# Result rows sent home by indexed transfers, experts' numbers read four pairs at a time, latent attention one step earlier

## The diff under test

Three things change. First, the experts' results are written by GpSimd with two indexed transfers a pair straight to rows ordered by token and choice (`home_rows`), and the second half of the attention loads a block's 8 rows a token with one plain transfer. For this each scattered row carries 9 words more (its token's 8 slots and a base), 272 words instead of 256, from which VectorE works out the home row of every slot, five small operations a pair; there are four result buffers instead of two, and part of `qz` holds buffers in the experts stage. Rows of unused slots go to spare rows at the end. Second, ScalarE reads the two expert numbers of a pair as one word, four pairs at a time at the head of its loop, and issues the loads of the pairs, while SyncE, and no longer GpSimd, refills the weight ring. Third, the latent attention's scores, maximum, exponential, turn and values each move up one step in the block.

```diff
-XS, YS = 4, 2
+XS, YS = 4, 4
+ROW = 272
+META = K + 1
+HOME = T * K + 2 * YS * P
...
-        slot8 = sb("slot8", [P, NB, K])
+        meta = sb("meta", [P, NB, META])
+        slot8 = meta[:, :, 0:K]
+        row_at = sb("row_at", [P, YS, 2])
+        own_slot = sb("own_slot", [P, 2, 2])
+        nth_slot = sb("nth_slot", [P, K])
+        row_nth = sb("row_nth", [P, 2])
+        row_idx = sb("row_idx", [P, YS, 2], U32)
...
-        xs = pr_mem[:, 0:XS * 2 * D].rearrange("p (j a d) -> p j a d", j=XS, a=2)
-        ys = sm_mem[:, 0:YS * 2 * D].rearrange("p (j a d) -> p j a d", j=YS, a=2)
-        xsT = sm_mem[:, YS * 2 * D:(YS + 2) * 2 * D].rearrange("p (j a c t) -> p j a c t", j=2, a=2, c=DC)
+        more_mem = qz[:].rearrange("p c u h t -> p (c u h t)")
+        xs = [m.rearrange("p (a d) -> p a d", a=2) for m in
+              [pr_mem[:, n * 2 * ROW:(n + 1) * 2 * ROW] for n in range(XS - 1)] + [more_mem[:, 0:2 * ROW]]]
+        ys = [m.rearrange("p (a d) -> p a d", a=2) for m in
+              [sm_mem[:, n * 2 * D:(n + 1) * 2 * D] for n in range(2)] +
+              [more_mem[:, 4 * D + n * 2 * D:4 * D + (n + 1) * 2 * D] for n in range(2)]]
+        xsT = sm_mem[:, 4 * D:8 * D].rearrange("p (j a c t) -> p j a c t", j=2, a=2, c=DC)
...
-        slot_rows = nc.dram_tensor("slot_rows", (SLOTS + E * P, D), F32, kind="Internal").ap()
-        slot_outs = nc.dram_tensor("slot_outs", (SLOTS, D), F32, kind="Internal").ap()
+        slot_rows = nc.dram_tensor("slot_rows", (SLOTS + E * P, ROW), F32, kind="Internal").ap()
+        home_rows = nc.dram_tensor("home_rows", (HOME, D), F32, kind="Internal").ap()
         xn_tiles = nc.dram_tensor("xn_tiles", (NB, P, D), F32, kind="Internal").ap()
         slot_pairs = slot_rows[0:SLOTS, :].rearrange("(u a p) d -> u p a d", a=2, p=P)
-        out_pairs = slot_outs.rearrange("(u a p) d -> u p a d", a=2, p=P)
+        home = home_rows[0:T * K, :].rearrange("(t p k) d -> t p k d", p=P, k=K)
...
-                sp.dma_start(x_out_st[:, j, :], xn_tiles[2 * i + j]).then_inc(scatter_in[j], 16)
+                sp.dma_start(x_out_st[:, j, 0:D], xn_tiles[2 * i + j]).then_inc(scatter_in[j], 16)
+                at = meta[:, bass.ds(2 * i + j, 1), :].rearrange("p a n -> p (a n)")
+                with nc.allow_non_contiguous_dma("9 words a row"):
+                    sp.dma_start(x_out_st[:, j, D:D + META], at).then_inc(scatter_in[j], 16)
...
-            def load_pair(j, g, first):
-                u = g * XS + j
-                if not first:
-                    sp.wait_ge(xs_turned, u - XS + 1)
-                sp.dma_start(xs[:, j, :, :], slot_pairs[u]).then_inc(xs_in[j], 16)
-
-            def store_pair(j, u):
-                sp.wait_ge(y_kept, u + 1)
-                sp.dma_start(out_pairs[u], ys[:, j % YS, :, :]).then_inc(y_out[j % YS], 16)
...
+            def load_expert(j, e):
+                end = sp.value_load(ends_row[0:1, bass.ds(e - RING, 1)], min_val=1, max_val=PAIRS + 1)
+                sp.wait_ge(pairs_done, end)
+                r = e % RING
+                sp.dma_start(ring_gu[:, r, :, 0:F], rows(A["L0_ffn_We_gate"][e])).then_inc(weights_in[j], 16)
+                sp.dma_start(ring_gu[:, r, :, F:2 * F], rows(A["L0_ffn_We_up"][e])).then_inc(weights_in[j], 16)
+                sp.dma_start(ring_d[:, r, :], A["L0_ffn_We_down"][e]).then_inc(weights_in[j], 16)
...
+            def load_rows(j, t):
+                sp.dma_start(rows_in[:, j, :, :], home[t]).then_inc(rows_ready[j], 16)
+
+            def announce_rows(j, g):
+                sp.wait_ge(rows_ready[j], 16 * (g + 1))
+                sp.sem_inc(rows_landed, 1)
+
+            def store_block(t):
+                sp.wait_ge(combined, t + 1)
+                sp.wait_ge(acc_done, t + 1)
+                sp.dma_start(yt[:, t, :], x_all[:, t, :]).then_inc(stored, 16)
+
+            for j in range(ROWS):
+                load_rows(j, j)
+            for j in range(ROWS):
+                announce_rows(j, 0)
+            with sp.Fori(1, NB // ROWS) as g:
+                for j in range(ROWS):
+                    sp.wait_ge(combined, (g - 1) * ROWS + j + 1)
+                    load_rows(j, g * ROWS + j)
+                    store_block((g - 1) * ROWS + j)
+                    announce_rows(j, g)
+            for j in range(ROWS):
+                store_block(NB - ROWS + j)
...
-            def gather(j, g, first=False, last=False):
...
-                    pool.indirect_dma_start(rows_in[:, j, k, :], None, slot_outs,
-                                            bass.IndirectOffsetOnAxis(ap=idx_st[:, j, k:k + 1], axis=0)
...
+            def send_home(j, u):
+                pool.wait_ge(y_kept, u + 1)
+                pool.sem_inc(blocks_begun, 1)
+                for a in range(2):
+                    pool.indirect_dma_start(home_rows, bass.IndirectOffsetOnAxis(ap=row_idx[:, j, a:a + 1], axis=0),
+                                            ys[j][:, a, :], None).then_inc(y_out[j], 16)
+
+            with pool.Fori(0, PAIRS // YS) as g:
+                for j in range(YS):
+                    send_home(j, g * YS + j)
...
+                    if s == 6 and live:
+                        latent_turn(i)
                     if s == 7 and live:
-                        latent_turn(i)
+                        latent_values(i)
                     if s == 0 and tail:
                         latent_out_turn(i - 1)
                     if s == 0 and tail and last_tail:
@@ -912,12 +905,10 @@
                         values(i - 1, s + NPAIR - 3, nth - 1)
                     if s >= 3 and live:
                         values(i, s - 3, nth)
-                    if s == 4 and live:
+                    if s == 3 and live:
                         latent_scores(i, nth)
                     if s == 5 and live and ahead:
                         project_qk(i + 1, 2)
-                    if s == 7 and live:
-                        latent_values(i)
...
-                    if s == 6 and live:
+                    if s == 5 and live:
                         latent_exp(i, nth)
                     if s < 2 and tail:
                         keep_prT(i - 1, s + NPAIR - 2, nth - 1)
                     if s >= 2 and live:
                         keep_prT(i, s - 2, nth)
-                    if s == 7 and live:
+                    if s == 6 and live:
                         keep_lprT(i)
...
+            def experts_of(u):
+                word = act.value_load(pair_row[0:1, bass.ds(u, 1)], min_val=0, max_val=E * E - 1)
+                return word % E, word // E
+
+            def keep_weights(j, u, experts, first):
                 if not first:
                     act.wait_ge(gu_ready, u - 1)
-                for a in range(2):
-                    e = act.value_load(expert_row[0:1, bass.ds(2 * u + a, 1)], min_val=0, max_val=E - 1)
+                for a, e in enumerate(experts):
                     act.wait_ge(experts_ready, e + 1)
                     last = nc.scalar.copy(wt[j % 2][:, a, :, :], ring_gu[:, e % RING, :, :])
                 last.then_inc(wt_ready, 1)
 
-            def step(j, g, nth, final):
+            def load_pair(j, u):
+                act.dma_start(xs[j], slot_pairs[u]).then_inc(xs_in[j], 16)
+
+            def step(j, g, nth, final, named, ahead=True):
                 u = g * XS + j
                 if not final:
-                    keep_weights((j + 1) % XS, u + 1, nth == 0)
+                    keep_weights((j + 1) % XS, u + 1, named[j], nth == 0)
                 silu(j, u, nth < 2)
                 if not final:
                     keep_tiles((j + 1) % XS, u + 1, nth == 0)
+                if ahead and nth > 0:
+                    act.wait_ge(row_meta, u)
+                    load_pair((j + XS - 1) % XS, u + XS - 1)
...
+                    named = [experts_of(g * XS + j + 1) for j in range(XS)]
                     for j in range(XS):
-                        step(j, g, MANY, False)
+                        step(j, g, MANY, False, named)
...
             act.wait_ge(cleared, 16 * (E // ZROWS))
+            for j in range(2):
+                act.wait_ge(scattered[j], 16 * K * (NB // 2))
...
-                    if s == 5 and live:
+                    if s == 4 and live:
                         latent_max(i, blk)
...
-            def keep_y(j, u, turn, first):
+            def keep_y(j, u, turn):
                 dve.wait_ge(pairs_done, u + 2)
-                if not first:
-                    dve.wait_ge(y_out[j % YS], 16 * turn)
-                v.tensor_copy(ys[:, j % YS, :, :].rearrange("p a d -> p (a d)"), (psM, psO)[j % 2][:]).then_inc(y_kept, 1)
+                if not (isinstance(turn, int) and turn == 0):
+                    dve.wait_ge(y_out[j], 32 * turn)
+                v.tensor_copy(ys[j].rearrange("p a d -> p (a d)"), (psM, psO)[j % 2][:]).then_inc(y_kept, 1)
+
+            def keep_meta(j, u, turn):
+                if not (isinstance(u, int) and u == 0):
```

(125 more changed lines are left out.)

6 lines of the change are left out of this document (removed).

## What the kernel has to compute

```python
xn = _layernorm(x, axis=-1)
local = _local_attention(heads(q), heads(k), heads(v))
lattn = jax.nn.softmax(lscores, axis=-1)
lat_out = jnp.einsum('bhsl,bhld->bhsd', lattn, rv)
mixed = gate * local + (1.0 - gate) * remote_h
...
tidx, tw = _gate(x, gate_w, gate_bias)
w_dense = jnp.zeros((T, E), tw.dtype).at[jnp.arange(T)[:, None], tidx].add(tw)
def body(acc, ws):
    wg, wu, wdn, cw = ws
    hmid = jax.nn.silu(x @ wg) * (x @ wu)
    return (acc + cw[:, None] * (hmid @ wdn), None)
...
x = x + attention(xn) + ffn(xn)
```

## Where the time went without the edit

| what | value |
|---|---|
| time, median of 3 runs | 1552.17 us (1544.11 to 1554.71) |
| the profiled execution's own time, and its span | 1566.45 us, 1564.9 us |
| busy: PE, PEld, DVE, ACT, POOL | 86%, 78%, 54%, 58%, 46% |
| chain that ended last: PE, issue, DVE, unknown queue, ACT | 76%, 7%, 6%, 5%, 3% |
| attention, first half (165 to 575 us): PE busy, clock | 345.37 of 410 us, 0.90 |
| experts (578 to 1100 us): PE busy, clock | 515.44 of 522 us, 0.99 |
| attention, second half (1100 to 1565 us): PE busy, clock | 383.86 of 465 us, 0.90 |

### Its profile

The page is one execution under the profiler, slowest core; times in us unless marked ns, Lnnn a source line. Parts: engine busy times, 40 slices in busy tenths (PEclk is TensorE's granted clock), DMA queues, the critical chain, the costliest instruction groups (busy, mean ns, idle before and its releaser), DMA issues.

```text
span 1564.9 us, 38388 instructions
## 1 busy us (share of the span) xinstructions
PE 1349.8 (86%) x9265; PEld 1227.1 (78%) x9267; DVE 847.4 (54%) x3412; ACT 912.1 (58%) x2383; POOL 721.9 (46%) x868
## 2 busy tenths in 40 slices
PE   3946878789889889999999999999779798887986
PEld 3936777678788779898889898989678687776876
DVE  6763444444445434444444444433456777667777
ACT  2314556565555566666666666666445565555654
POOL 7525666666666602223222223100566666666662
PEclk9767989988988989999999999999988989899988
DMA  7134443342222216767777767655233223232331
GB/s 224 48 152 168 138 151 134 127 158 84 91 87 91 87 45 193 214 211 222 220 214 213 220 203 223 201 161 158 85 88 86 86 80 91 80 87 84 89 87 50
DMA packets 151276, 212.47 MB, mean 136 GB/s; under 512 B 20929, under 2 KB 126146, under 8 KB 150210
## 3 DMA queue, kind: packets, MB, share of 16 engines
q1 hardware_dynamic: 117442, 114.41, 23.5%
q0 software_dynamic: 33792, 97.56, 19.7%
HBM read 111.24 MB, written 100.66 MB: 135 GB/s over the span
## 4 chain that ended last, share of the span: by engine, by line
PE 76%; issue 7%; DVE 6%; another core or an unknown queue 5%; ACT 3%; SPq 2%; DVEq 0%; DMA 0%; ACTq 0%
PE psS L960 19%; PE psS L833 10%; PE psT L847 5%; PE psT L944 5%; PE psO L969 4%; PE psM L969 4%; PE psQ L780 3%; PE psV L820 2%; PE psV L791 2%; PE psT L861 2%; PE psQ L801 2%; PE psT L860 2%; PE psT L859 1%; PE psO L861 1%
## 5 line engine op out<-in xcount | busy, mean ns | idle before, releaser
L658 POOL DMA_INDIRECT shared_mem<-slot_outs,idx_st x256 | 275.3, 1075 | 153.2 <-issue 79.2
L960 PEld LDWEIGHTS psS<-sm,wt 128*128 128x128 f32 x2560 | 299.5, 193 | 40.7 <-ACT sm L1220 37.4
L599 POOL DMA_INDIRECT slot_rows<-x_out_st,idx_st x256 | 259.2, 1013 | 156.4 <-issue 58.4
L960 PE MATMUL psS<-sm,wt 128*128 128x128 f32 x2560 | 325.8, 281 | 3.3 <-ACT sm L1220 1.3
L833 PE MATMUL psS<-kT,qz 128*128 128x192 f32 x1024 | 248.0, 367 | 22.6 <-issue 11.9
L1235 ACT COPY wt<-shared_mem 128x512 f32 x320 | 197.9, 618 | 101.7 <-issue 99.3
L1134 ACT COPY prT<-psT 128x384 f32<-128x384 f32 x256 | 121.9, 476 | 222.5 <-remote 144.3
L1126 ACT ACTIVATE pr<-sm,nmax 128x192 f32<-128x192 f32 x512 | 205.1, 449 | 35.9 <-issue 17.1
L847 PE MATMUL psT<-ident,pr 128*128 128x128 f32 x768 | 141.3, 297 | 71.1 <-ACT prT L1134 56.5
L833 PEld LDWEIGHTS psS<-kT,qz 128*128 128x128 f32 x1024 | 181.3, 209 | 23.8 <-issue 19.3
L567 POOL DMA_DIRECT2D shared_mem<-in_L_ffn_We_gate x56 | 39.4, 704 | 334.4 <-PE psM L969 181.7
(11 more groups left out here) (266 smaller groups left out, 2465.6 us busy)
## 6 DMA issues: line engine op xcount, KB each, us to landing
pr<-slot_rows SPq DMA_DIRECT2D x160, 256.0 KB, 3.1
slot_outs<-sm SPq DMA_DIRECT2D x160, 256.0 KB, 2.4
slot_rows<-wt SPq DMA_DIRECT2D x16, 512.0 KB
shared_mem<-in_L_ffn_We_gate POOLq DMA_DIRECT2D x56, 128.0 KB, 3.6
shared_mem<-in_L_ffn_We_up POOLq DMA_DIRECT2D x56, 128.0 KB, 3.8
shared_mem<-in_L_ffn_We_down POOLq DMA_DIRECT2D x56, 128.0 KB, 3.8
x_all<-in_L_attn_x SPq DMA_DIRECT2D x4, 1024.0 KB, 9.7
xn_tiles<-sm SPq DMA_DIRECT2D x32, 128.0 KB, 1.7
```

Source lines behind the costliest of these rows:

```text
L599: pool.indirect_dma_start(slot_rows, bass.IndirectOffsetOnAxis(ap=idx_st[:, j, k:k + 1], axis=0), x_out_st[:, j % 2, :], None).then_inc(sc ...
L658: pool.indirect_dma_start(rows_in[:, j, k, :], None, slot_outs, bass.IndirectOffsetOnAxis(ap=idx_st[:, j, k:k + 1], axis=0)).then_inc(rows ...
L960: last = mm(psS[:, j % 2, (2 * a + n) * P:(2 * a + n + 1) * P], wt[j % 2][:, a, c, n * F:(n + 1) * F], xsT[:, j % 2, a, c, :], start=(c == ...
```

## A guess before measuring

TensorE was taken to set the experts' pace at 3.24 us a pair, with the gain in the attention: 26 us (latent steps) and 9 us (stalls) less 10 us, 25 us faster, so 1528 us, range 1485 to 1572.

## On the chip

The kernel now needs 2.7% more time.

The changed kernel took 1595.26 us (median of 3 runs, 1586.39 to 1596.88) beside 1552.17 us: a ratio of 1.0274 with a 95% interval of 1.0191 to 1.0357, slower, where 1528 us was forecast. The profiled execution's span grew from 1564.9 to 1593.5 us, 28.6 us where the medians differ by 43.1, as the profiled execution of the kernel before was 14 us above its median.

A forecast was written before the change was run, and what follows sets the result against it.

The forecast's parts named there:

- GpSimd keeps up with two indexed transfers a pair: Experts: two indexed transfers take GpSimd 2.77 us of a pair's 3.24 us, so it keeps up, with little to spare.
- The strongest case that the prediction made for a slower kernel: Experts: GpSimd takes 3.5 us a pair, 160 pairs lose 42 us, time near 1569 us; slower by over 1% 0.21.
- standstills in each block of the attention: Second half of attention: without the gathers' indexed traffic, a tenth of 5.4 us of stalls over 16 blocks returns, 9 us.
- were never what VectorE waited for: Second half of attention: VectorE did not wait for the gathers; only their indexed traffic leaving was credited, with 9 us.
- the latent steps, one step earlier: Attention: moving the latent steps one earlier gives back 0.8 us in each of 32 blocks, 26 us, as an estimate.
- The wait of 2.18 us for the latent result: Attention blocks: TensorE waits 2.18 us for the latent result; earlier latent steps were expected to return 0.8 us a block.
- the four reads of ScalarE at a time: Experts: bunched reads on ScalarE were put at a cost of 6 us on the stage.
- VectorE's five operations and the moved loads: Experts: VectorE, over half its time free, takes five small operations more a pair; ScalarE's relief beside TensorE's pace is worth nothing.
- The 4 us for first pairs that are fetched later: Experts: first pairs fetched later cost 4 us, by the 3.1 us that a pair takes to land.

## Looking back

### Why the prediction was wrong

The main cause: while GpSimd's indexed transfers run, the signals by which TensorE tells other engines that it is done come late, by up to microseconds. The change moved that cost from the second half of the attention (466.5 to 369.1 us, 97.4 us gained) to the experts, where 320 indexed transfers replace plain stores (519.0 to 651.3 us, 132.3 us lost). With plain transfers in their place, which leave the rows in the slots' order, and with ScalarE reading one pair's expert numbers at a time instead of four pairs', the experts took 521.6 us; with the reads spread in this way and the transfers left indexed, 624.1 us. So 102.5 us hang on the transfers being indexed, about what the attention gained by their leaving. The bunched reads add to it: with them spread, and nothing else undone, the ratio to the kernel before fell from 1.0274 to 1.0120.

Point by point:

- That GpSimd keeps up with two indexed transfers a pair, and so costs nothing, was the step that failed. It did keep up: it was busy 46.14 of 100 us, and waited for VectorE. But the prediction asked only whether GpSimd itself would set the pace. The price, put at nothing, was 73.4 us with the reads bunched (651.3 us, and 577.9 with plain stores) and 102.5 us with them spread, and it fell on the others: SiLU, which waits for the gate and up matmuls, started more than 0.3 us late in 34 of 160 pairs, 48.6 us in sum, and in none of the kernel before or with plain stores. What waits for VectorE or ScalarE started on time. The strongest case that the prediction made for a slower kernel, GpSimd itself setting the pace at 3.5 us a pair and a time near 1569 us, had the right transfers and the wrong mechanism.
- That the standstills in each block of the attention (3.55 us of ScalarE and 1.85 us of VectorE, released by nothing that the profile names) would shrink by a tenth, 9 us, once the gathers left, was the right place with the size wrong: they went altogether, and the half became 97.4 us shorter. The prediction had no working for the tenth. In the kernel before, plain loads of the same size from the same queue in place of the gathers make that half 364.7 us. The sentence that the gathers "were never what VectorE waited for" was true of their data and beside the point. Part of the gain goes with TensorE's clock: over that half its mean granted clock was 0.90 before and 0.98 after (the trace goes back and forth between two levels, 1.2 and 2.4 GHz), and the same matmuls kept it busy for 385.3 and 340.9 us, 44.4 us of the 97.4. In the experts it went the other way, 513.2 us at 1.00 before and 541.1 us at 0.97 after.
- That the latent steps, one step earlier, would give 26 us fell: with them put back the second half took 364.9 us (369.1 with the move), so there the move gave nothing. In the first half, where the scatters stay, it may have given up to 9.5 us (482.2 us with the steps put back, 472.7 with the move, one execution each), which stays open. The wait of 2.18 us for the latent result was not a matter of the order of the steps: VectorE's three operations on that result started 1.85 us late, as TensorE's signal to VectorE came late, and TensorE went on 0.06 us after the last of them.
- That the four reads of ScalarE at a time would cost 6 us, a figure without working, was mis-sized: the reads hold it idle for 2.97 us at the head of its loop, TensorE passes on 1.10 us of that in the turn shown, and with plain stores the stage took 577.9 us with the reads together and 521.6 us with them spread, 56.3 us. With indexed transfers spreading them gave 27.2 us (651.3 to 624.1 us). Removing one of the two delays alone gave less (27.2 and 73.4 us) than both together (129.7 us), so they seem to hide each other in part; stretches with indexed transfers vary by some 14 us, less than the 29 us that are missing. The free time of ScalarE was there on average; that buffers two pairs deep do not let it catch up is argued and was not tested.
- That VectorE's five operations and the moved loads cost nearly nothing held: with plain stores and spread reads the stage took 521.6 us with all of them, and 519.0 before. The 4 us for first pairs that are fetched later did not appear as such: ahead of turning the first pair TensorE stood still for 0.86 us in both kernels, and for 1.97 us instead of 0.67 ahead of its first gate and up matmul.

A rival for the late hand-overs is a refetch of code in the loops. The Trainium skill (Runtime: NRT & Kernel Launch, Instruction fetch mechanics) says that a taken branch to a page that is not loaded forces a fetch before the engine goes on. The trace shows none of it here: the two instruction queues moved 19 and 23 packets in the kernel before and as many in the changed one, a single one of them between 623 and 1196 us, while the experts' loops ran.

What stays open is what inside an indexed transfer does it, and why it is TensorE's signals that suffer. The Trainium skill (DMA: Bandwidth & Descriptors, SWDGE vs HWDGE vs iDMA) says that direct and indirect transfers issued from GpSimd both go through its software descriptors; the trace agrees as far as it goes, as plain and indexed stores stand on the same queue with the same 28800 packets. So neither the queue nor the traffic is it, nor the rows' addresses, which changed nothing (3.89 and 3.90 us a pair). That an indexed transfer also keeps GpSimd busy longer, 961 against 540 ns, was not taken apart from the index. Nor do these runs tell whether the delay is as long when no trace is taken: the executions told of here come with spans and granted clocks from the profiler, and it is in the stretches with indexed transfers that its record of updates has gaps (342 of 1206 missing between 640 and 1090 us; none of 1111 in the kernel before).

### What to carry to other kernels

Price an indexed transfer by what it does to the other engines beside it, not only by the time of the engine that issues it: look for stretches in which engines resume long after the TensorE work that they wait for has ended, and try the same bytes as plain transfers in that stretch. Moving them from one busy stage to another gained nothing here: they cost 0.40 us each in the attention and 0.32 us each in the experts. And reads of registers were better spread over the loop: free time on average did not pay for a stall of 2.97 us at one place.

### What the runs showed of the hardware that had not been expected

256 indexed loads cost the second half of the attention 101.8 us against plain ones of the same size (466.5 and 364.7 us), 0.40 us for each; 320 indexed stores cost the experts 102.5 us (624.1 and 521.6 us), 0.32 us for each. It is TensorE's signals that come late. In the experts of the changed kernel SiLU, which waits for TensorE, started up to 2.69 us late (over 0.3 us in 34 of 160 pairs), and VectorE's multiplication, which waits for ScalarE, never more than 0.04 us late. Where no indexed transfers run, semaphore updates are recorded in full and on time (none later than 0.3 us of 1212, 1543 and 1707 in the experts of three kernels: before, with plain stores, and with plain stores and spread reads).
